# Last block's attention on the context: exponentials read from PSUM a head at a time, and a new order of the four instruction lists

### Which function is being tuned?

```python
xn = _ln(x, lnx_g, lnx_b)                       # x: 64 x 128 x 128
yn = _ln(y, lny_g, lny_b)                       # y: 64 x 77 x 64, the context
q = jnp.einsum('bsc,hcd->bhsd', xn, wq)         # 16 heads, D = 32
k = jnp.einsum('btc,hcd->bhtd', yn, wk)
v = jnp.einsum('btc,hcd->bhtd', yn, wv)
a = jax.nn.softmax(jnp.einsum('bhsd,bhtd->bhst', q, k) * D ** (-0.5), axis=-1)
o = jnp.einsum('bhst,bhtd->bhsd', a, v)
o = o.transpose(0, 2, 1, 3).reshape(x.shape[0], x.shape[1], H * D)
x_out = x + o @ li1_w + li1_b
```

### What was edited?

For the second attention only: `direct` is now true, so the maximum becomes a minimum of negated scores, ScalarE's exponential reads the PSUM bank with the minimum as bias, head by head, and `shift` is gone. TensorE waits for the exponential, not for `shift`, before it writes the bank again. The queries are scaled by `-scale` as they are fetched. Each of the four lists gets a new order and a lag of its own for every step.

```diff
+def placed(steps, words):
+    out = []
+    for word in words.split():
+        name, lag = word.split(":")
+        out.append((steps[name][0] if isinstance(steps[name], tuple) else steps[name], int(lag)))
+    assert len(out) == len(steps)
+    return out
...
-        sm = Softmax(st, g, scores, [4] * 4, T, scale, turned, split=not first, direct=first)
+        sm = Softmax(st, g, scores, [4] * 4, T, scale, turned, split=not first, direct=True)
...
             def _(pool):
-                    names = "deviation_y spread deviation3 begin_y"
+                    names = ("spread:3 begin_y:5 deviation_y:1 deviation3:0")
...
             def _(pe):
-                        pe.wait_ge(sm.s_exp if first else sm.s_shift, due)
+                        pe.wait_ge(sm.s_exp, due)
...
-                    names = ("turn_p0 score0 turn_p1 turn score1 turn_o queries output turn_p2 score2 weigh0 turn_p3 keys "
-                             "weigh1 score3 weigh2 values weigh3")
+                    names = ("values:2 weigh2:4 weigh3:4 turn_p0:3 turn_p1:3 score0:2 turn_o:4 turn:1 score1:2 score2:2 queries:1 "
+                             "output:4 turn_p2:3 keys:1 weigh0:3 weigh1:3 turn_p3:3 score3:2")
...
             def _(act):
-                        act.copy(dst, pa[:, :]).then_inc(s_qT, 1)
+                    act.activation(dst, pa[:, :], ACT.Copy, scale=-scale).then_inc(s_qT, 1)
...
-                         **numbered("exp", lambda it, c: (sm.exponential_of_bank if first else sm.exponential)(act, it, c), 4, 4), "fetch_x": (fetch_x, 3),
+                         **numbered("exp", lambda it, c: sm.exponential_of_bank(act, it, c), 4, 4), "fetch_x": (fetch_x, 3),
...
-                    names = "fetch_p0 fetch_x fetch_o fetch_p1 fetch_q fetch_p2 exp0 exp1 fetch_k fetch_p3 exp2 exp3 fetch_v"
+                    names = ("fetch_k:3 fetch_p2:5 fetch_p3:5 exp1:4 fetch_v:3 exp2:4 fetch_p0:4 fetch_x:2 fetch_o:5 exp3:4 "
+                             "fetch_q:2 fetch_p1:4 exp0:3")
...
             def _(dve):
-                                 **numbered("shift", lambda it, c: sm.shift(dve, it, c), 4, 4),
-                    names = ("divide maximum0 remainder0 shift0 stats_z add remainder1 maximum1 shift1 maximum2 remainder2 "
-                             "sum0 shift2 remainder3 maximum3 sum2 shift3 sum1 hat sum3 values")
+                    names = ("sum3:6 remainder2:6 remainder3:6 divide:6 values:4 maximum3:5 sum0:5 hat:2 remainder0:5 stats_z:1 "
+                             "maximum0:4 maximum1:4 sum2:5 add:6 remainder1:5 sum1:5 maximum2:4")
```

More of the change, by code:

```diff
@@ L67, in first_of, with numbered @@
     return isinstance(it.b, int) and it.b == 0
-def numbered(name, step, count, lag):
+def numbered(name, step, count, lag=None):
     return {f"{name}{c}": (lambda it, c=c: step(it, c), lag) for c in range(count)}
@@ L2272, in _ @@
                     steps.update(deviation_y=(lambda it: ny.inverse_deviation(pool, it), 2), begin_y=(begin_y, 4))
-                    names = "deviation_y spread deviation3 begin_y"
-                skewed(pool, g.B, in_order(steps, names), 8)
+                    names = ("spread:3 begin_y:5 deviation_y:1 deviation3:0")
+                skewed(pool, g.B, (placed if not first else in_order)(steps, names), 8)
             @block.tensor
@@ L2347, in _ @@
                 else:
-                    names = ("turn_p0 score0 turn_p1 turn score1 turn_o queries output turn_p2 score2 weigh0 turn_p3 keys "
-                             "weigh1 score3 weigh2 values weigh3")
-                skewed(pe, g.B, in_order(steps, names), 8)
+                    names = ("values:2 weigh2:4 weigh3:4 turn_p0:3 turn_p1:3 score0:2 turn_o:4 turn:1 score1:2 score2:2 queries:1 "
+                             "output:4 turn_p2:3 keys:1 weigh0:3 weigh1:3 turn_p3:3 score3:2")
+                skewed(pe, g.B, (placed if not first else in_order)(steps, names), 8)
             @block.scalar
@@ L2371, in fetch_q @@
                     dst = qT[it.par][:, :, :].rearrange("p j t -> p (j t)")
-                    if first:
-                        act.activation(dst, pa[:, :], ACT.Copy, scale=-scale).then_inc(s_qT, 1)
-                    else:
-                        act.copy(dst, pa[:, :]).then_inc(s_qT, 1)
+                    act.activation(dst, pa[:, :], ACT.Copy, scale=-scale).then_inc(s_qT, 1)
                 def fetch_k(it):
@@ L2405, in _ @@
                 else:
-                    names = "fetch_p0 fetch_x fetch_o fetch_p1 fetch_q fetch_p2 exp0 exp1 fetch_k fetch_p3 exp2 exp3 fetch_v"
-                skewed(act, g.B, in_order(steps, names), 8)
+                    names = ("fetch_k:3 fetch_p2:5 fetch_p3:5 exp1:4 fetch_v:3 exp2:4 fetch_p0:4 fetch_x:2 fetch_o:5 exp3:4 "
+                             "fetch_q:2 fetch_p1:4 exp0:3")
+                skewed(act, g.B, (placed if not first else in_order)(steps, names), 8)
             @block.vector
@@ L2487, in _ @@
                     steps.update(stats_z=(stats_z, 2), values=(value_remainder, 3),
-                                 **numbered("shift", lambda it, c: sm.shift(dve, it, c), 4, 4),
                                  **numbered("remainder", lambda it, c: sm.remainder(dve, it, c), 4, 5))
-                    names = ("divide maximum0 remainder0 shift0 stats_z add remainder1 maximum1 shift1 maximum2 remainder2 "
-                             "sum0 shift2 remainder3 maximum3 sum2 shift3 sum1 hat sum3 values")
-                skewed(dve, g.B, in_order(steps, names), 8)
+                    names = ("sum3:6 remainder2:6 remainder3:6 divide:6 values:4 maximum3:5 sum0:5 hat:2 remainder0:5 stats_z:1 "
+                             "maximum0:4 maximum1:4 sum2:5 add:6 remainder1:5 sum1:5 maximum2:4")
+                skewed(dve, g.B, (placed if not first else in_order)(steps, names), 8)
 class GroupNorm:
```

### What does the profiler show before the change?

The page is one execution under the profiler, slowest core; times in us unless marked ns, Lnnn a source line. Parts: engine busy times, 40 slices in busy tenths (PEclk is TensorE's granted clock), DMA queues, the critical chain, the costliest instruction groups (busy, mean ns, idle before and its releaser), DMA issues. The chain is left out here.

```text
span 5521.9 us, 132231 instructions
## 1 busy us (share of the span) xinstructions
PE 4866.2 (88%) x41147; PEld 3582.1 (65%) x41147; DVE 3831.6 (69%) x9641; ACT 2814.5 (51%) x6222; POOL 2176.7 (39%) x3095
## 2 busy tenths in 40 slices
PE   7998999999942998899899989999998899998898
PEld 4665668888831565566566667777776677776554
DVE  5786867777765333777777667777767789997444
ACT  4665765555520333455555556666663455554344
POOL 4552001111137000777433357777767433333200
PEclk9998999999965999777999989999999999999978
DMA  1004100000011333100000000000000000000000
GB/s 40 7 10 195 77 1 6 5 5 5 5 65 43 136 135 118 28 23 21 28 1 0 0 6 0 0 0 0 0 1 7 3 2 2 2 2 7 0 14 17
DMA packets 108950, 140.34 MB, mean 25 GB/s; under 512 B 35832, under 2 KB 83257, under 8 KB 103997
## 3 DMA queue, kind: packets, MB, share of 16 engines
q1 hardware_dynamic: 100544, 120.88, 6.4%
q0 software_dynamic: 8192, 16.79, 1.0%
HBM read 47.44 MB, written 58.72 MB: 19 GB/s over the span
## 5 line engine op out<-in xcount | busy, mean ns | idle before, releaser
L2264 POOL TENSOR_TENSOR l3a_probs<-l3a_probs,l3a_later 128x512 f32<-128x512 f32 x256 | 323.9, 1295 | 3.2 <-DVE l3a_total L2456 3.2
L275 ACT ACTIVATE l3a_probs<-l3a_scores,l3a_mx 128x128 f32<-128x128 f32 x1024 | 298.6, 398 | 43.4 <-DVE l3a_mx L249 42.6
L2250 POOL TENSOR_TENSOR l3a_keys<-l3a_kT,head 128x2048 f32<-128x2048 f32 x64 | 230.4, 3600 | 224.9 <-ACT l3a_kT L2381 224.9
L321 PE MATMUL l3a_po<-l3a_vals,l3a_probsT 128*128 128x32 f32 x2048 | 265.9, 274 | 25.7 <-ACT l3a_probsT L302 25.7
L321 PEld LDWEIGHTS l3a_po<-l3a_vals,l3a_probsT 128*128 128x128 f32 x2048 | 251.8, 194 | 43.9 <-ACT l3a_probsT L302 43.9
L2312 PE MATMUL l3a_scores<-l3a_keys,l3a_qT 128*128 128x512 f32 x512 | 268.2, 628 | 4.2 <-POOL l3a_keys L2250 4.2
L181 POOL TENSOR_TENSOR l1x_ve<-l1x_mv,eps 128x1 f32<-128x1 f32 x64 | 12.1, 190 | 647.6 <-DVE l1x_mv L173 647.6
L1747 POOL TENSOR_TENSOR l2f_hid<-l2f_prod,l2f_route 128x512 f32<-128x512 f32 x128 | 152.1, 1193 | 254.3 <-DVE l2f_prod L1894 250.9
L2456 DVE TENSOR_REDUCE l3a_total<-l3a_probs 128x4 f32<-128x512 f32 x256 | 174.6, 682 | 72.9 <-ACT l3a_probs L275 67.8
L1633 PE MATMUL l1e_h<-l1e_xhi,l1f_parts 128*128 128x512 f16 x640 | 204.3, 380 | 9.7 <-DVE l1e_gated L1691 8.2
L2250 POOL TENSOR_TENSOR l3c_keys<-l3c_kT,head 128x1232 f32<-128x1232 f32 x64 | 144.0, 2251 | 157.0 <-ACT l3c_kT L2381 157.0
(11 more groups left out here) (581 smaller groups left out, 16839.8 us busy)
## 6 DMA issues: line engine op xcount, KB each, us to landing
l_rows<-l0f_zeros SPq DMA_DIRECT2D x34, 1024.0 KB, 26.8
l1f_parts<-l1f_split SPq DMA_DIRECT2D x40, 512.0 KB, 3.6
l1e_x_in<-l_rows SPq DMA_DIRECT2D x40, 256.0 KB, 2.8
l1f_down<-l1f_w SPq DMA_DIRECT2D x40, 256.0 KB, 2.4
l_rows<-l1e_y_out SPq DMA_DIRECT2D x40, 256.0 KB, 2.7
l1f_w<-in_L_W SPq DMA_DIRECT2D x16, 256.0 KB, 3.5
out_x<-x_res SPq DMA_DIRECT2D x16, 256.0 KB, 2.0
x_res<-in_x SPq DMA_DIRECT2D x1, 3840.0 KB, 12.3
```

The lines of the kernel that those rows point to most:

```text
L275: last = act.activation(self.probs[it.par][:, h, :], self.view(c)[:, h - a, :], ACT.Exp, bias=self.mx[it.par][:, h:h + 1], scale=-1.0)
L321: last = pe.matmul(out_of(h), p[c % 2][:, cols], v, start=(i == 0), stop=(i == len(products) - 1))
L2250: pool.tensor_tensor(keys[it.par][:, :, :, :], kT[it.par][:, :, :].unsqueeze(2).to_broadcast([P, J, G4, T]), g.head32[:, :].unsqueeze(1).u ...
L2264: pool.tensor_tensor(v, v, later[:, :].unsqueeze(1).to_broadcast([P, 4, T]), ALU.mult).then_inc(s_masked, 1)
```

### How fast was the old version?

| what | value |
|---|---|
| time, median of 3 runs | 5571.12 us (5564.99 to 5577.65) |
| the profiled execution's own time | 5523.67 us |
| its span | 5521.9 us |
| mean granted TensorE clock, whole span | 0.924 |
| TensorE (PE) busy | 4866.2 us, 88% |
| VectorE (DVE) busy | 3831.6 us, 69% |
| ScalarE (ACT) busy | 2814.5 us, 51% |
| GpSimd (POOL) busy | 2176.7 us, 39% |
| the stage l3c | from about 4290 us to 5045 us of the span |

### What was predicted before the run?

The prediction took TensorE as the bound, with only its idle 0.70 us an element to gain. It booked 0.6 us: 64 x 0.6 = 38 us, 5571 - 38 = 5533 us, range 5502 to 5564 us.

### Did it help?

The edit saved 1.5% of the run time.

| | before | after |
|---|---|---|
| time, median of 4 runs | 5572.14 us (5564.99 to 5577.65) | 5483.95 us (5480.32 to 5502.38) |
| ratio, 95% interval | | 0.9849 (0.9824 to 0.9874) |
| profiled execution's time | 5523.67 us | 5484.36 us |
| first to last scores of the stage, from the traces | 714.4 us | 639.0 us |

A forecast was written before the change was run, and what follows sets the result against it.

The forecast's parts named there:

- The step that failed: Second attention, steady part: TensorE, busy 10.55 of 11.25 us an element, is the bound; only its idle 0.70 us lies on the path.
- Hidden waiting: Modelled matmul ends in TensorE's busy time hide more waiting; if that also goes, 1 us an element, about 5507 us.
- the term that was booked: TensorE's idle time in the second attention: 0.6 us off each element, 64 x 0.6 = 38 us.
- VectorE's freed time: Removing the subtraction takes 1.87 us an element off VectorE, leaving it 8.3 us; not counted as gain.
- ScalarE's longer work: ScalarE loses 1.7 us an element and gains 16 small exponentials, at most 4.7 us, so comes to at most 9.4 us.
- the other side of the prediction: ScalarE's longer exponentials delay fetches and hold banks; the lists lock 0.3 us an element longer, 5590 us; slower had chance 0.09.
- The new order: Four other steps between values and turn should remove TensorE's wait before the next rows' turn, 0.67 us an element.

### Why was the prediction wrong: right in its direction, capped by a busy time that held waits?

The prediction was 5533 us with a range of 5502 to 5564 us; measured were 5483.95 us, 88 us below before where 38 were forecast.

**The step that failed.** The prediction took TensorE as the bound, with 10.55 us of work in an element of 11.25 us, and said that only its idle 0.70 us could go; it booked 0.6 us and put the waits hidden in the busy time at nothing in its sum. Measured was 1.20 us an element (first to last scores of the stage 714.4 us before, 639.0 after). The same matmuls are busy 9.99 us an element in the changed kernel, at full clock in both, so 10.55 us was never TensorE's work alone. The profile models the end of a matmul, and short pauses can hide under it: one chunk of scores apart from the others counted as 0.69 to 0.78 us, two chunks in a row as 1.24. Two runs confirm that 10.55 us was not the bound. A third of the products with the values, by an estimate 0.4 us of TensorE work an element or 26 us in all, was left out. In the kernel before this took 6 us off the stage, in the changed kernel 17 us. The kernel before was bound by waits between the lists, the changed one mostly by TensorE. The Trainium skill, "Perfetto Trace Analysis", section "Identifying the Most-Contended Engine", says that matmul busy is not a good measure of how close TensorE is to its peak and advises the busy share of the weight loads. This case agrees: that share was 72% before (430.40 of 600 us) and 78% after (390.59 of 500 us), beside matmul shares of 94% and 99%. The page's reason is that pipelined instructions look smaller in the trace; here the busy time erred the other way and looked larger than the work, by 0.56 us an element.

**Hidden waiting as a side remark.** The prediction named it, at 0.4 us on top of its 0.6, 1 us an element and 5507 us in all, but kept it out of the sum. It was nearly half of the gain: of the 1.20 us, the busy time of the same work gave 0.56 us and the visible idle time 0.64 us (0.70 before, 0.06 after). So the term that was booked was sized well, and the one that was left out makes up most of the miss.

**VectorE's freed time.** It was put at 1.87 us an element, measured were 1.65 (VectorE's busy time went from 10.14 to 8.49 us), and it was rightly not booked as gain. With the direct exponentials alone, in the old order, the first to last scores took 716 us, no less than before, and the kernel 5555.25 us, ratio 0.9979 (0.9957 to 1.0001). In that kernel ScalarE's work was 114 us longer in the stage as well, and whether the freed time alone would have brought something without it was not tried.

**ScalarE's longer work.** The bound was 4.7 us for 16 exponentials and 9.4 us in all; measured 190.1 / 49.75 = 3.8 us and 8.4 us. The longer period that the other side of the prediction expected from it did not come in the new order. In the old order VectorE's wait for ScalarE's fetch of the turned probabilities rose from 13.2 to 51.4 us in 500 us, with the stage no longer than before.

**The new order.** The prediction let it remove one wait, TensorE's 0.67 us before the turn of the next rows, and this wait went. Its reason, that the new order puts four other steps between `values` and `turn`, was a misreading: TensorE's old list already had four there (`weigh3`, `turn_p0`, `score0`, `turn_p1`), the new one has six. With the new order and the old subtraction the kernel took 5645.11 us (ratio 1.0142, 1.0112 to 1.0173) and the scores 786 us.

**The main cause, then, is the two halves together.** The first to last scores took 714 us with neither half, 716 with the direct exponentials alone, 786 with the new order alone and 639 with both. The new order lets TensorE work through an element in 10.05 us, but only while VectorE delivers early. With sums that nobody reads put back behind two of VectorE's four maxima, 0.9 us an element, the scores took 737 us instead of 639 and the kernel 5572.9 us, ratio to before 1.0026 (1.0011 to 1.0041): the whole gain gone. With four it took 5608.99 us. The sums delay VectorE's addition of the output product, which frees the bank that TensorE's next products with the values write. With two sums TensorE stood 0.65 to 0.71 us at 32 such places between 4400 and 5060 us, and within 2 us of 24 of them its clock fell to half, 1.2 of 2.4 GHz, for about 7 us. Of the 98 us lost, 75 are longer busy time of the same matmuls and 23 idle time. The mean granted clock of 0.88 over those 737 us stands for up to 88 us, by an estimate. That the falls follow the pauses is seen; what sets them off is not shown, as the kernel before paused for 0.67 us in each of 53 elements and kept full clock. All this is a loss inside the new order; the clock is no part of the 88 us gained. The Trainium skill, "TensorE: Matmul & The Clock Gate", section "HAM oscillation — how this bites in real kernels", describes a kernel whose TensorE falls back to half rate with each wait for a transfer. Here the falls come behind waits for VectorE and not for a transfer, with TensorE busy 96% of the time in that stretch (708.40 of 737.10 us).

**What stays open.** Which of the four lists, and which moves in them, carry the gain was not tried, nor whether some other order would gain with the subtraction kept. Taking away the one wait before the turn is not the key: fetching the values and taking their remainder sooner in the old order moved that wait to another step and made the kernel slower (5599.19 us, scores 752 us). Some 8 of the 88 us lie outside the stage by the traces and were not traced further; stages that the change does not touch differ by more than that between executions.

### What carries over to other kernels?

When TensorE looks 94% busy, do not cap a gain at the remaining idle time: compare the busy time of the same matmuls where they run in a row with where they stand alone, read the share of the weight loads, or leave a known piece of TensorE work out and see how much comes back. Work taken off an engine that is not the bound may give nothing in the old order and still be what a better order needs, so judge the two together. A tight order can have a cliff: 0.9 us more work on VectorE per element of 10 us cost 98 of 639 us here, much of it in stretches at half clock that began behind pauses of about 0.7 us. Pauses of the same length did no such harm in the old order, so read the granted clock after each change of an order and do not judge by the length of a pause.

### What did the hardware show that I had not expected?

- The clock in a stage that is 94 to 96% busy. The kernel before kept 2.4 GHz in the steady part of the stage (granted clock 1.00) at 94% matmul busy, with a pause of 0.67 us in the same place of each element. With two idle sums TensorE was 96% busy and yet ran with a mean granted clock of 0.88, falling to 1.2 GHz for about 7 us at a time behind 24 of 32 pauses of 0.65 to 0.71 us. What tells the two kernels apart for the clock was not found.
- An idle subtraction of two SBUF operands on VectorE took 0.47 us as a rule, but 41 of 256 took 1.03 to 2.46 us. All 41 began while GpSimd's multiplication of the keys ran, as the one of 2.35 us below, begun 0.24 us behind a multiplication of 2.25 us. The 21 that began before such a multiplication or within 0.03 us of its start kept their 0.47 us. A sum with one SBUF operand of the same size kept its 0.46 us throughout, though 62 of 256 ran beside such a multiplication. The Trainium skill, "GPSIMD Engine Reference", section "Specifications", says that GpSimd shares its SBUF interfaces with VectorE, with contention for VectorE instructions with two SBUF inputs; the trace agrees:

```profile
4627.92 2.35 DVE L2500 TENSOR_TENSOR l3c_junk<-l3c_wq,l3c_col 128x308 f32<-128x308 f32 x1
```

```profile
4627.68 2.25 POOL L2262 TENSOR_TENSOR l3c_keys<-l3c_kT,head 128x1232 f32<-128x1232 f32 x1 [3.40 <-ACT l3c_kT L2390]
```
